# Another order of the calls in the per-batch pass of all four compute engines

**Profile.** The page is one execution under the profiler, slowest core; times in us unless marked ns, Lnnn a source line. Parts: engine busy times, 40 slices in busy tenths (PEclk is TensorE's granted clock), DMA queues, the critical chain, the costliest instruction groups (busy, mean ns, idle before and its releaser), DMA issues.

```text
span 384.9 us, 5742 instructions
## 1 busy us (share of the span) xinstructions
PE 322.9 (84%) x1658; PEld 256.1 (67%) x1658; DVE 290.8 (76%) x810; ACT 197.8 (51%) x347; POOL 236.6 (61%) x287
## 2 busy tenths in 40 slices
PE   1879659997999978996999979996999979958880
PEld 0647447875787757875787758875787757757560
DVE  3766957799678966898679966898679954857960
ACT  3676436842686146741785247741785257613220
POOL 6257423698448853797538844787538863732675
PEclk9999869999899989999899969999899989989996
DMA  7800000000000000000100000000000010000001
GB/s 223 255 1 2 0 2 0 3 0 2 27 1 2 1 2 28 1 2 0 30 1 0 3 17 11 2 1 3 27 1 2 1 29 0 0 0 3 1 1 53
DMA packets 7284, 7.06 MB, mean 18 GB/s; under 512 B 812, under 2 KB 5828, under 8 KB 7254
## 3 DMA queue, kind: packets, MB, share of 16 engines
q1 hardware_dynamic: 7254, 6.70, 5.9%
HBM read 4.60 MB, written 2.10 MB: 17 GB/s over the span
## 4 chain that ended last, share of the span: by engine, by line
PE 42%; POOL 24%; DVE 13%; issue 9%; ACT 3%; POOLq 1%; DVEq 0%; ACTq 0%
PE bank L301 38%; POOL sum L1510 7%; DVE xn L984 6%; POOL sum L1515 5%; POOL act_l L1502 5%; PE bank L311 4%; POOL sel L1520 2%; POOL rs L1455 2%; DVE prod L1214 1%; ACT act_h L695 1%; DVE st L971 1%; DVE qk_sum L1136 1%; DVE qk_rs L1140 1%; DVE qk L1145 1%; ACT act_s L748 1%
## 5 line engine op out<-in xcount | busy, mean ns | idle before, releaser
L1502 POOL TENSOR_TENSOR act_l<-act_c,act_h 128x512 fp32r<-128x512 f32 x64 | 83.8, 1320 | 55.1 <-ACT act_h L695 54.5
L748 ACT ACTIVATE act_s<-bank,vec 128x512 f32<-128x512 f32 x72 | 49.5, 688 | 25.1 <-PE bank L301 24.8
L1082 DVE TENSOR_TENSOR act_c<-act_s,bank 128x512 f32<-128x512 f32 x64 | 43.7, 683 | 23.8 <-ACT act_s L748 9.1
L1510 POOL TENSOR_TENSOR sum<-prod 128x512 f32<-128x512 f32 x32 | 43.3, 1353 | 13.7 <-DVE prod L1214 13.7
L695 ACT ACTIVATE act_h<-act_c 128x512 fp32r<-128x512 f32 x64 | 39.3, 623 | 18.8 <-PE bank L301 14.5
L984 DVE TENSOR_SCALAR xn<-xs,mv,rs 128x128 f32<-128x128 f32 x64 | 42.1, 716 | 7.1 <-POOL rs L1455 7.1
L301 PE MATMUL bank<-row_s,ones_s 128*128 128x512 f32 (+1 forms) x104 | 42.0, 404 | 5.6 <-ACT attT L695 4.1
L1214 DVE TENSOR_TENSOR prod<-bank,mask 128x512 f32<-128x512 f32 x64 | 42.6, 677 | 3.5 <-PE bank L301 3.4
L301 PE MATMUL bank<-xh,wup_h 128*128 128x512 f32 x72 | 34.7, 482 | 0.0
L301 PE MATMUL bank<-act_h,wdn_h 128*128 128x512 f32 x72 | 30.1, 418 | 3.3 <-POOL act_l L1502 3.3
L301 PE MATMUL bank<-xl,wup_h 128*128 128x512 f32 x72 | 32.1, 446 | 0.0
(11 more groups left out here) (186 smaller groups left out, 835.5 us busy)
## 6 DMA issues: line engine op xcount, KB each, us to landing
out<-xs SPq DMA_DIRECT2D x8, 256.0 KB, 2.3
wup<-w_up SPq DMA_DIRECT2D x1, 576.0 KB, 3.6
wdn<-w_dn SPq DMA_DIRECT2D x1, 576.0 KB
wex<-w_ex SPq DMA_DIRECT2D x1, 512.0 KB
cst<-consts SPq DMA_DIRECT2D x1, 281.5 KB, 3.0
xs<-x SPq DMA_DIRECT2D x1, 256.0 KB, 2.8
wqkv<-w_qkv SPq DMA_DIRECT2D x1, 192.0 KB
wpj<-w_pj SPq DMA_DIRECT2D x1, 64.0 KB, 2.6
```

Of the source, the lines that this page charges most:

```text
L748: nc.scalar.activation(act_s[k][:, :], UP[k % 2][:, :], ACT.Silu, bias=vec[:, V_UP + e:V_UP + e + 1]).then_inc(s_silu, 1)
L1082: v.tensor_tensor(act_c[k % NC][:, :], act_s[k][:, :], CB[:, :], ALU.mult).then_inc(s_scaled, 1)
L1502: g.tensor_tensor(act_l[k % NR][:, :], src[:, :], act_h[k % NR][:, :].bitcast(F32), ALU.subtract).then_inc(s_act_l, 1)
L1510: g.tensor_tensor(sum4[b][:, :, :], prod[b][:, 0], prod[b][:, 1], ALU.add).then_inc(s_sum4, 1)
```

**Starting point.**

| what | value |
|---|---|
| time, median of 3 runs (lowest to highest) | 386.57 us (385.77 to 387.74) |
| profiled execution: time, span | 386.75 us, 384.9 us |
| TensorE matmul busy | 322.9 us, 84% |
| VectorE busy | 290.8 us, 76% |
| ScalarE busy | 197.8 us, 51% |
| GpSimd busy | 236.6 us, 61% |
| mean granted TensorE clock | 0.942 of full speed |
| DMA | 18 GB/s on average |

**Task.**

```
xn = layernorm(x)
s  = causal linear attention(xn), one small head tiled 16 times, projected
f  = sum over 8 experts of comb[e] * (silu(xn @ up_w[e]) @ down_w[e])   # top 2 of 8 by a softmax gate
     + one shared expert
x  = x + s * silu(f)

xn = layernorm(x)
q, k, v = xn @ Wq, Wk, Wv ; q, k = softmax over groups of 8 channels (16 heads)
s  = ((q @ (k.T @ v)) * 1/(q . sum k) + q) @ Wp
f  = expert_W[argmax(mlp(xn))] applied to xn                            # 1 of 8
x  = x + s * silu(f)
```

**Patch.** The calls of `iteration` are the same on each engine, and only their order differs. In `head`, and in `tail`, nothing moves. `a_xT` gets one more wait, for the first batch alone, on the load of the constants.

```diff
--- before.py
+++ after.py
@@ -313,6 +313,8 @@
 
 
             def a_xT(c):
+                if c == 0:
+                    pe.wait_ge(s_proj_in, 16 * 4)
                 pe.wait_ge(s_xn0, c + 1)
                 if positive(c):
                     pe.wait_ge(s_combT, c)
@@ -564,55 +566,55 @@
                 m_up(i, 0)
                 m_up(i, 1)
                 m_bcast(i, 1)
+                l_qkv(i - 1, 0)
                 m_up(i, 2)
+                m_up(i, 3)
+                m_bcast(i, 2)
                 l_hid(i - 1)
-                l_qkv(i - 1, 0)
-                m_bcast(i, 2)
-                m_up(i, 3)
+                m_down(i, 0)
+                m_bcast(i, 3)
+                l_logits(i - 1)
                 m_up(i, 4)
-                l_logits(i - 1)
                 m_up(i, 5)
+                m_down(i, 1)
+                l_qkv(i - 1, 1)
                 m_up(i, 6)
-                m_bcast(i, 3)
+                m_bcast(i, 4)
+                l_qkv(i - 1, 2)
+                m_up(i, 7)
+                m_bcast(i, 5)
                 a_xT(i + 1)
-                m_up(i, 7)
                 m_up(i, 8)
-                m_down(i, 0)
-                l_qkv(i - 1, 1)
-                m_bcast(i, 4)
-                m_down(i, 1)
-                l_qkv(i - 1, 2)
-                l_expert(i - 1, 0)
-                m_bcast(i, 5)
-                a_prj(i + 1)
-                m_down(i, 2)
                 l_qkv(i - 1, 3)
                 m_bcast(i, 6)
+                m_down(i, 2)
+                a_prj(i + 1)
+                m_bcast(i, 7)
+                l_expert(i - 1, 0)
                 m_down(i, 3)
                 a_kvg(i + 1)
-                m_bcast(i, 7)
-                l_expert(i - 1, 1)
                 m_down(i, 4)
+                a_state(i + 1)
                 m_bcast(i, 8)
                 a_wei(i + 1)
                 m_down(i, 5)
+                m_down(i, 6)
+                l_expert(i - 1, 1)
+                m_down(i, 7)
                 l_expert(i - 1, 2)
-                m_down(i, 6)
-                a_state(i + 1)
-                m_down(i, 7)
                 m_down(i, 8)
+                a_out(i + 1)
                 l_expert(i - 1, 3)
-                a_out(i + 1)
-                l_expert(i - 1, 4)
+                l_ctx(i - 1)
                 m_pT(i)
                 l_qT(i - 1)
-                l_ctx(i - 1)
-                a_sT(i + 1)
+                l_expert(i - 1, 4)
+                l_nd(i - 1)
                 l_expert(i - 1, 5)
-                l_nd(i - 1)
-                a_comb(i + 1)
                 l_expert(i - 1, 6)
                 l_expert(i - 1, 7)
+                a_comb(i + 1)
+                a_sT(i + 1)
                 l_attT(i - 1)
                 l_proj(i - 1)
                 l_xT(i)
@@ -870,40 +872,40 @@
                 m_silu(i, 0)
                 m_silu(i, 1)
                 m_high(i, 0)
+                l_v(i - 1, 0)
                 m_silu(i, 2)
+                m_high(i, 1)
                 l_relu(i - 1)
-                m_high(i, 1)
                 m_silu(i, 3)
-                l_v(i - 1, 0)
                 m_silu(i, 4)
                 m_silu(i, 5)
+                l_exp(i - 1, 0)
                 m_silu(i, 6)
+                l_v(i - 1, 1)
+                m_high(i, 2)
+                m_high(i, 3)
+                l_exp(i - 1, 1)
+                l_v(i - 1, 2)
                 m_silu(i, 7)
+                a_xh(i + 1)
                 m_silu(i, 8)
-                a_xh(i + 1)
-                m_high(i, 2)
-                l_v(i - 1, 1)
-                l_exp(i - 1, 0)
-                m_high(i, 3)
-                l_v(i - 1, 2)
-                l_exp(i - 1, 1)
                 m_high(i, 4)
+                l_v(i - 1, 3)
+                m_high(i, 5)
                 a_prj(i + 1)
-                l_v(i - 1, 3)
+                m_high(i, 6)
                 l_exp(i - 1, 2)
-                m_high(i, 5)
-                m_high(i, 6)
+                a_state(i + 1)
                 m_high(i, 7)
                 l_exp(i - 1, 3)
+                a_exp(i + 1)
                 m_high(i, 8)
-                a_state(i + 1)
-                a_exp(i + 1)
                 m_gate(i)
                 a_oh(i + 1)
                 l_qT(i - 1)
-                a_sTb(i + 1)
                 l_attT(i - 1)
                 a_combT(i + 1)
+                a_sTb(i + 1)
                 l_xh(i)
                 l_gate(i - 1)
 
@@ -1309,54 +1311,54 @@
 
             def iteration(i):
                 m_scale(i, 1)
+                m_scale(i, 2)
+                l_max(i - 1, 0)
                 a_stats(i + 1)
+                l_subtract(i - 1, 0)
                 a_aggr(i + 1)
-                m_scale(i, 2)
+                m_scale(i, 3)
+                l_top8(i - 1)
+                l_topi(i - 1)
                 a_norm(i + 1)
-                l_top8(i - 1)
-                l_max(i - 1, 0)
-                m_scale(i, 3)
-                l_topi(i - 1)
-                l_subtract(i - 1, 0)
+                m_scale(i, 4)
                 l_max(i - 1, 1)
-                m_scale(i, 4)
+                l_subtract(i - 1, 1)
                 l_mask(i - 1)
+                m_scale(i, 5)
                 a_xl(i + 1)
-                l_subtract(i - 1, 1)
+                m_scale(i, 6)
                 l_max(i - 1, 2)
-                m_scale(i, 5)
+                l_subtract(i - 1, 2)
+                m_scale(i, 7)
+                l_max(i - 1, 3)
                 l_prod(i - 1, 0)
-                l_subtract(i - 1, 2)
-                m_scale(i, 6)
-                l_max(i - 1, 3)
-                m_scale(i, 7)
                 a_kvg(i + 1)
                 a_top8(i + 1)
                 l_subtract(i - 1, 3)
+                a_topi(i + 1)
                 m_scale(i, 8)
+                a_wm(i + 1)
+                l_total(i - 1)
+                a_tot(i + 1)
+                a_onehot(i + 1)
+                l_recip(i - 1)
+                a_den(i + 1)
+                l_softmax(i - 1)
                 l_prod(i - 1, 1)
-                l_total(i - 1)
-                a_wm(i + 1)
-                l_recip(i - 1)
-                a_topi(i + 1)
                 l_prod(i - 1, 2)
-                l_softmax(i - 1)
-                a_onehot(i + 1)
-                l_prod(i - 1, 3)
                 m_pT(i)
                 a_ohs(i + 1)
-                a_tot(i + 1)
+                l_prod(i - 1, 3)
+                l_ctx(i - 1)
+                m_x1(i)
+                l_stats(i)
                 l_prod(i - 1, 4)
-                a_den(i + 1)
-                m_x1(i)
-                l_ctx(i - 1)
-                l_stats(i)
-                l_prod(i - 1, 5)
+                l_aggr(i)
                 l_dinv(i - 1)
                 l_attm(i - 1)
+                l_prod(i - 1, 5)
+                l_prod(i - 1, 6)
                 l_addq(i - 1)
-                l_aggr(i)
-                l_prod(i - 1, 6)
                 l_prod(i - 1, 7)
                 l_norm(i)
                 l_xl(i)
@@ -1564,24 +1566,24 @@
                 a_comb(1)
 
             def iteration(i):
-                a_rstd(i + 1)
                 m_low(i, 0)
                 m_low(i, 1)
+                a_rstd(i + 1)
                 m_low(i, 2)
                 m_low(i, 3)
                 m_low(i, 4)
                 m_low(i, 5)
+                a_lsh(i + 1)
                 m_low(i, 6)
                 m_low(i, 7)
-                a_lsh(i + 1)
                 m_low(i, 8)
-                l_sum(i - 1, 0)
                 a_e12(i + 1)
-                l_sum(i - 1, 1)
                 a_w12(i + 1)
                 a_comb(i + 1)
+                l_sum(i - 1, 0)
+                l_sum(i - 1, 1)
+                l_rstd(i)
                 l_sum(i - 1, 2)
-                l_rstd(i)
                 l_sum(i - 1, 3)
                 l_fin(i - 1)
```

**Forecast.** Near the end of a pass VectorE's list was taken as the bound, so the period follows ScalarE's last exponential. Table loads leaving 2.3 us in each of six passes gave 386.6 + 14 = 400.6 us; predicted 400 us, range 386 to 412 us.

**After the run.** New time over old: 1.030, so slower.

The changed kernel takes 398.53 us (median; 397.14 to 401.43), and the kernel before, run beside it, 387.15 us. The ratio is 1.030, with a 95% interval of 1.022 to 1.038: the change makes the kernel slower by about 11.4 us. The profiled execution has a span of 395.4 us.

The account below looks back on a forecast made before the run.

Parts of the forecast that it names:

- The period follows the last exponential on ScalarE: End of a pass: VectorE is busy 16.0 us almost without a gap, so the last exponential, at 205.20 us, sets the period.
- Four loads of 1.28 us a pass are new: ScalarE, exponentials between silus 5, 6 and 7: four more table loads a pass, 5.1 us, about 3 ahead of silu 8.
- ScalarE's idle time hides part of the 5.1 us of the four loads: ScalarE: some load time vanishes in idle time; an estimated 2.3 us of 5.1 us remain at the end of a pass.
- VectorE's work between the last exponential and the normalisation keeps its sum: VectorE, end of a pass: the work from the last exponential to the normalisation keeps its total, so no change there.
- The earlier reciprocal root on GpSimd: GpSimd, end of a pass: the root moves ahead of one sum, which can return about 0.36 us of VectorE's wait.
- TensorE's closing gaps count for little: TensorE, end of a pass: work moves into gaps of 0.60, 0.69 and 1.97 us; little counts, since TensorE does not set the end.
- The sum: Whole kernel: 2.3 us a pass remain, about 14 us over six passes, added to 386.6 us for 400.6 us.
- The way to a faster kernel: Whole kernel: idle time absorbs all loads, about 2 us of closing gaps go each pass, 374.5 us; faster by over 0.5%: 0.17.

**Why the prediction was right.**

The main cause of the slower time is ScalarE's table loads. The new list puts two exponentials between silus, which makes 24 new loads of 1.283 us each (30.8 us). With silu computed in those two places, every call and wait unchanged and no extra load, the kernel takes 375.1 us instead of 398.5 us. With the same number of loads added to the kernel before, that one takes 413.6 us instead of 386.8 us.

The prediction said 400 us, with 386 to 412 us, and the time was 398.5 us. The direction and its cause were right; that the number came so close was luck, as the last point shows. Its terms, one by one:

- *The period follows the last exponential on ScalarE, since VectorE is busy from there to the normalisation.* Right for this change: between the changed kernel and the one with silu in the two places, the last exponential moved by 3.64 us and the pass by 3.65 us. It is not the whole rule. What the pass follows is the start of VectorE's sum of the exponentials. In the kernel before, that sum began 0.50 us after the last exponential had ended, since VectorE was still busy with earlier calls. And with the two early exponentials moved behind the last silu, the last exponential came as early as with silu (22.52 and 22.55 us into the pass), but VectorE reached the sum 0.90 us later, and the period was 0.8 us longer.
- *Four loads of 1.28 us a pass are new, about three of them ahead of the last silu.* The count is right: 24 more loads in six passes. All four come ahead of the last silu.
- *ScalarE's idle time hides part of the 5.1 us of the four loads, and 2.3 us remain.* The kind was right and the size, for which the prediction gave no working, too small. With the loads taken out, 23.5 / 6 = 3.9 us a pass went away. In the kernel before, the same loads, with two tiny exponentials a pass, cost 26.7 / 6 = 4.5 us a pass. About 0.6 us a pass of the changed kernel is the lower TensorE clock behind a wait that follows the loads: its one pass without that fall of the clock took 43.77 us, a later one with it 44.37 us.
- *VectorE's work between the last exponential and the normalisation keeps its sum.* Wrong. From the sum of the exponentials to the normalisation it fell from 15.99 to 14.60 us. The rows of the two stretches show where. A mask product and an index search, 1.10 us together, stand ahead of the sum in the new list, and one more product of the expert outputs stands behind it, which adds 0.40 us. The wait of 0.36 us for GpSimd's root is gone, and other calls became shorter or longer, 0.33 us less together. Putting just the mask product and the search back, in the kernel with silu in the two places, added only 0.33 us to the stretch, because a cast behind them became shorter by 0.9 us, and the period grew by about as much (0.38 us).
- *The earlier reciprocal root on GpSimd, which the normalisation waits for, returns about 0.36 us a pass.* The wait of 0.36 us did go, but as a price of the move it is far too small. With GpSimd's root alone put back behind the third sum, in the kernel with silu in the two places, the time is 398.4 us instead of 375.1 us, 3.9 us a pass. VectorE then waits 1.94 us for it. The 0.36 us was the wait in the old order, and a move's worth in the new order could not be read from it.
- *TensorE's closing gaps count for little.* Right. The last gap fell from 1.97 to 0.74 us, but the way from the normalisation to the next pass did not become shorter (2.93 us before, 3.15 us after).
- *The sum.* The prediction had 2.3 us a pass for all of it. The measured parts are +3.9 us for the loads and -2.0 us for the order (375.1 against 386.8 us without the extra loads), 1.9 us together. The term for the loads was 1.6 us too small, and the order's 2.0 us were not in the sum at all, so two misses nearly cancelled. The way to a faster kernel that the prediction named (idle time hides all loads, about 2 us a pass come from the closing gaps, 374.5 us) met the 375.1 us of the new order without the extra loads, but by luck too. In the passes shown, 1.38 of the 1.93 us come from VectorE's shorter stretch from the sum to the normalisation, and none shows from the closing gaps; and idle time does not hide the loads.

**What to carry to other kernels.**

When the calls of an engine with function tables are put in another order, count first how often neighbours need different tables, and price each new switch at its full load: here 24 of them cost 0.98 us each in the new order and up to 1.11 us in the old one, of 1.28 us, on an engine that was only 51% busy. A good order and a bad detail can come in one change: the same order with two calls moved behind the last silu took 380.7 us instead of 398.5 us, so take a slower change apart before dropping it. The wait that a move takes away in the old order is no price for the move in the new one: GpSimd's root, behind which 0.36 us were waited before, was worth 23.4 us in all in the new order. The lists around it decide who waits.

**What the runs showed of the hardware.**

Some small instructions of VectorE took about three to six times as long while GpSimd worked. VectorE's timeline of the changed kernel has both within one pass: the four parts of a normalisation while GpSimd had nothing to do (it was idle from 198.8 to 204.3 us) and while GpSimd added (it was busy for 2.85 of the 3.09 us):

```profile
198.93 1.10 DVE L986 TENSOR_SCALAR xn<-xs,mv,rs 128x128 f32<-128x128 f32 x4
...
231.38 3.09 DVE L986 TENSOR_SCALAR xn<-xs,mv,rs 128x128 f32<-128x128 f32 x4
```

The first of the two, layer 1's, took 3.05 us in the kernel before, where it ran beside GpSimd's act_l. The casts agree: in the kernel with silu in the two places the one of 128x8 took 1.08 us and ended 0.02 us after GpSimd's act_l (244.04 + 1.08 = 245.12 and 242.55 + 2.55 = 245.10 us). With the mask product and the search put back behind the sum it came later and took 0.17 us. The Trainium skill ("SBUF — State Buffer", section "Who interferes with whom") says that casts and tensor_scalar, in modes that use two ports, can contend with GpSimd for a shared pair of ports, and that the later one is blocked in full; the cast's end at the end of act_l agrees with that. So a new order also changes the durations of the calls, and a sum of old durations is off by that.

TensorE's clock at the start of a pass differed with the gap ahead of it. Stretches of 17 us from the opening of a pass, before and then after the change; the columns are the stretch, busy time and instructions of each engine, then the granted TensorE clock as a share of full speed:

```profile
182.37:199.37 17.00, 16.64 (x76) 13.59 (x77) 11.39 (x38) 12.82 (x23) 6.53 (x7) 0.90 0.06 17
```

```profile
190.16:207.16 17.00, 15.21 (x74) 11.94 (x74) 11.07 (x37) 14.14 (x23) 8.64 (x9) 1.00 0.06 17
```

Behind a gap of 1.97 us the clock was at the lower of its two levels (1.2 GHz) for a part of the stretch, behind 0.74 us it stayed at 2.4 GHz. With GpSimd's root alone put back in the kernel with silu in the two places, the gap grew from 0.73 to 2.67 us, the granted clock of the first 17 us fell from 1.00 to 0.91, and the part of the pass ahead of the next transposes, with the same calls, took 13.97 instead of 12.67 us. But the length of a wait does not settle it: in the changed kernel the same wait of 1.86 us in mid-pass was followed by the lower clock in one pass and by 2.4 GHz in another. How much of the order's 2.0 us a pass comes from the clock stays open, since the lists at the start of a pass differ too.
